# Sending the rows of the maxima from ScalarE's own DMA queue instead of SyncE's, in a decoder layer with two attentions and 14 experts

## The chip, the cores and the metric

One core of a Trainium2 chip runs the whole kernel in one launch. The metric is the time of one execution on the device in microseconds (us). Engines are named as in the profile: PE (TensorE, matrix products), ACT (ScalarE), DVE (VectorE), POOL (GpSimd) and SP (SyncE, which here only issues transfers). PEld is the weight load of PE. SPq and ACTq are the streams of instructions in which SP and ACT issue their transfers; in the rows of the DMA views, q1 is the queue of the transfers that SP issues and q10 that of those that ACT issues. Both are carried by the same 16 DMA engines.

## What is computed

The input x is 2 x 1024 tokens of 256 numbers; ctx is 2 x 77 tokens of 256. Cut to what matters:

```python
x = x + self_attn(layernorm(x))          # causal, 16 heads of 16, one shared key and value head
x = x + cross_attn(layernorm(x), ctx)    # 16 heads of 16, 77 keys
x = x + moe(layernorm(x))                # 14 experts, top 2 of each token
# in both attentions:
att = softmax(q @ k.T * 0.25)            # per head
y = att @ v
```

## The kernel before

**Tiles.** The 2048 tokens are 16 tiles of 128 queries. The list `items` has 32 entries n: the 16 tiles in self-attention (n = 0 to 15, kind "S"), then the same 16 in cross-attention (n = 16 to 31, kind "X"). For every tile the kernel first finds, per query and head, the largest score, and then computes the scores again, transposed, with that maximum already taken off, so that the exponential can be taken straight from PSUM.

**The way of a maximum.** For tile n, PE computes the scores (step "max", line 1255, with a mask at line 1258), DVE reduces them to the negated maximum (line 973), and POOL splits that number into three bf16 parts (step "mp", lines 628 to 632, tile `MP`: 128 queries by 3 parts by 16 heads). PE turns `MP` (step "mt", line 1263), ACT copies the turned parts from PSUM to `MT` (line 750, 48 partitions by 128 queries, one of four buffers), and then a transfer of 12 KB moves them to their place: three rows, 96 to 98, of `QT` (line 487). `QT` is the moving operand of the second pass: rows 0 to 95 hold six parts of the query of each head, rows 96 to 98 the three parts of its maximum. The second pass (step "st", line 1276 in self-attention, line 1283 in cross-attention) multiplies 99 rows, and waits before its first unit of tile n until that transfer has landed (semaphore `mrows`, line 1269). ACT takes the exponential of every unit (line 758), and PE multiplies the result with the values (step "pv", lines 1294 and 1299). A unit is four heads by 128 keys; three PSUM banks hold units that wait for ACT. The output then goes through a copy of ACT ("yf", line 765), a turn on PE (line 1307), a division on DVE (lines 990 and 991), a second turn and copy (lines 1313 and 771), a product with the output weights ("proj", line 1322) and an addition to x on DVE (line 999).

**The order of the work.** A function `schedule()` gives every step of every tile a due time and sorts the steps; the five engines' programs each walk this one list and take the steps that are theirs, in its order. An engine never changes that order: what stands behind a wait waits as well.

**What SP issues, in that order.** Besides the 32 transfers of maxima ("mt", lines 483 to 487), SP's program holds the writes of a chunk of query parts to DRAM ("qw", line 491, two per chunk of four tiles), their reads back into `QT` ("rd", line 498, three per chunk: 768, 512 and 256 KB), and from the end of self-attention on the loads of the experts' weights ("load", lines 512 and 514, two of 512 KB per expert). Each waits on the semaphore of what it sends or overwrites: "mt" on ACT's copy (`mt_ready`), "qw" on POOL's split, "rd" on the writes having landed, "load" on DVE having read the staging buffer empty.

**What ACT does, in that order.** The copies and exponentials named above, the copies of each chunk's preparation (for instance line 714, whose result DVE needs at line 937), from the end of self-attention on the higher halves of the experts' weights ("high", line 801, which waits for the load), and four transfers of the third layer norm (line 778). After the attentions come the router and the experts; ACT's exponentials of the experts and SP's last transfers stand outside the change.

Of the kernel before, what the change touches and what calls it, by code (L numbers as in the profile page):

```python
# [14 lines left out]
P = 128  # L15
# [7 lines left out]
def decoder_layer(nc, x, ctx_in, w_down, w_qup, w_kvup, w_proj, w_qkv, b_qkv, w_out, b_out,  # L23
# [11 lines left out]
    KQ = SPLIT * HD  # L35
# [20 lines left out]
    with ExitStack() as stack:  # L56
# [35 lines left out]
        QT = place([NC, H, CHUNK], BF16)  # L92
# [200 lines left out]
        def where(n):  # L293

            kind, t = items[n]
            return kind, t, t // NT, t % NT, t // 4, (t % 4) * P
# [140 lines left out]
        def slot_of(o):  # L437
            return bank(ring_home[o])
# [32 lines left out]
        @block.sync  # L471
        def _(sp):
            for c in range(NC):
                sp.dma_start(X[:, 4 * c:4 * c + 4, :],
                             x[c // 2, (c % 2) * CHUNK:(c % 2 + 1) * CHUNK].rearrange("(n p) d -> p n d", p=P)).then_inc(x_loaded[c], 16)
                if c == 1:
                    sp.wait_ge(x_loaded[0], 16)
            for b in range(B):
                sp.dma_start(CX[:, b, :], ctx_in[b]).then_inc(ctx_loaded, 16)
            for q in credited:  # L480
                sp.sem_inc(q, CREDIT)
            for kind, n, k in order:
                if kind == "mt":
                    what, t, b, i, c, col = where(n)

                    sp.wait_ge(mt_ready, n + 1)
                    sp.dma_start(QT[KQ:KQ + 3, c, :, col:col + P], MT[:, n % 4, :]).then_inc(mrows[n % 4], 16)
                elif kind == "qw":

                    sp.wait_ge(split_ready, 2 * n + k + 1)  # L490
                    sp.dma_start(QS[n][:, k * P:(k + 1) * P, :].rearrange("r p t -> p r t"),
                                 SPL[:, n % 2, :, k, :]).then_inc(qs_written[n % 2], 16)
                elif kind == "rd":

                    sp.wait_ge(qs_written[n % 2], 32 * (n // 2 + 1))
                    parts = QS[n].rearrange("r (d h) t -> (r d) (h t)", d=HD)
                    for row, count in ((0, 3), (3, 2), (5, 1)):
                        sp.dma_start(QT[row * HD:(row + count) * HD, preps[n][1], :, :].rearrange("p h t -> p (h t)"),
                                     parts[0:count * HD, :]).then_inc(qt_loaded[n], 16)
                elif kind == "load":  # L500
                    slot_, a = ROUNDS[n]
                    if use(n) > 0:
                        sp.wait_ge(raw_low[a], use(n))
                    elif a == 0:

                        sp.wait_ge(st_full, unit_at[(number[("S", N - 1)], 4 * quads(N - 1) - 1)] + 1)
                    elif a == 1:
                        sp.wait_ge(ring_full, full_at[("xt", 2 * NC - 1, 1)])
                    else:
                        sp.wait_ge(pv_done, len(quad_at))  # L510
                        sp.wait_ge(yf_turned, 2 * N)
                    sp.dma_start(STAGES[a][:, 0:WPE].rearrange("p (c f) -> p c f", c=C),
                                 w1[slot_].rearrange("(c p) f -> p c f", p=P)).then_inc(raw_loaded[a], 16)
                    sp.dma_start(STAGES[a][:, WPE:2 * WPE].rearrange("p (c f) -> p c f", c=FC),
                                 w2[slot_].rearrange("(c p) f -> p c f", p=P)).then_inc(raw_loaded[a], 16)

            sp.wait_ge(inverted, 1)
            sp.dma_start(b2all[:], b2.rearrange("e d -> (e d)").partition_broadcast(P).rearrange("p (e d) -> p e d", e=E)
                         ).then_inc(b2_loaded, 16)


            def back(g):
                return slice(g * (N // GROUPS), (g + 1) * (N // GROUPS))

            for a in range(2):
                sp.wait_ge(ys_stored[a], 16 * ((NX + 1 - a) // 2))
            for g in range(GROUPS):
                sp.dma_start(RET[:, 0, back(g), :],
                             YD[0:N * P].rearrange("(p n) d -> p n d", n=N)[:, back(g), :]).then_inc(returned[g], 16)
            for g in range(GROUPS):  # L530
                if g < BY_POOL:
                    sp.wait_ge(fin_pool, g + 1)
                else:
                    sp.wait_ge(fin_ready, g - BY_POOL + 1)
                sp.dma_start(out.rearrange("b (n p) d -> p (b n) d", p=P)[:, back(g), :],
                             FINAL[:, back(g), :]).then_inc(stored, 16)
            sp.wait_ge(stored, 16 * GROUPS)
# [127 lines left out]
        def _(act):  # L665
# [24 lines left out]
            for o in order:  # L690
# [54 lines left out]
                elif kind == "mt":  # L745
                    full(o)

                    if n >= 4:
                        act.wait_ge(mrows[n % 4], 16 * (n // 4))
                    nc.scalar.copy(MT[:, n % 4, :], slot_of(o).bitcast(BF16)[0:3 * H, 0:P]).then_inc(mt_ready, 1)  # L750
                elif kind == "st":
                    q = unit_at[(n, k)]
                    rows = P if items[n][0] == "S" else S
                    act.wait_ge(st_full, q + 1)

                    if q >= RING:
                        act.wait_ge(pv_done, (q - RING) // 4 + 1)
                    nc.scalar.activation(PRING[q % RING][0:rows], bank(q % RING_AT)[0:rows], ACT.Exp,  # L758
                                         scale=SCALE).then_inc(p_ready, 1)
                elif kind == "yf":  # L760
                    act.wait_ge(pv_done, quad_at[(n, quads(n) - 1)] + 1)

                    if n >= 2:
                        act.wait_ge(yf_turned, n - 1)
                    nc.scalar.copy(YF[:, n % 2, :], bank(PV_BANK)).then_inc(yf_ready, 1)
                elif kind == "yt":
                    act.wait_ge(yn_transposed, n + 1)

                    if n >= 2:
                        act.wait_ge(proj_done, n - 1)  # L770
                    nc.scalar.copy(YT[:, n % 2, :, :], slot_of(o)[:, 0:D].rearrange("p (c t) -> p c t", c=C)).then_inc(yt_ready, 1)
                elif kind == "rx":
                    full(o)
                    nc.scalar.copy(XT[:, :, k * 2 * P:(k + 1) * 2 * P],
                                   slot_of(o).rearrange("p (c t) -> p c t", c=C)).then_inc(xt3_ready, 1)
                elif kind == "xd":
                    act.wait_ge(x3_ready, 4 * n + 4)
                    act.dma_start(XD.rearrange("(p n) d -> p n d", n=N)[:, 4 * n:4 * n + 4, :],
                                  XN3[:, 4 * n:4 * n + 4, :]).then_inc(x3_stored, 16)
                elif kind == "ex":  # L780
                    act.wait_ge(lg_ready, n + 1)
                    nc.scalar.activation(ex[:, 4 * n:4 * n + 4, :], lg[:, 4 * n:4 * n + 4, :], ACT.Exp).then_inc(ex_ready, 1)
                elif kind == "high":
                    slot_, a = ROUNDS[n]
                    act.wait_ge(raw_loaded[a], 32 * (use(n) + 1))
                    if k == 0:

                        if slot_ < 8:
                            act.wait_ge(st_full, unit_at[(number[("X", 4 * (slot_ // 2) + 3)], 3)] + 1)
                        elif slot_ == 8:  # L790
                            act.wait_ge(st_full, unit_at[(number[("S", N - 1)], 4 * quads(N - 1) - 1)] + 1)
                        elif slot_ == 9:
                            act.wait_ge(raw_low[0], USES[0])
                        elif slot_ == 10:
                            act.wait_ge(ring_full, full_at[("q", 2 * NC - 1, 1)])
                        elif slot_ == 11:
                            act.wait_ge(x1_ready, N)
                        else:
                            act.wait_ge(qs_written[0], 32 * NC)
                            act.wait_ge(qs_written[1], 32 * NC)  # L800
                    ins = nc.scalar.activation(W16[:, slot_, k, 0, :], STAGES[a].rearrange("p (m x) -> p m x", m=2)[:, k, :],
                                               ACT.Copy, scale=UP)
                    ins.then_inc(raw_high[a], 1)
# [659 lines left out]
```

## Time and profile before

| | |
|---|---|
| median of 3 runs | 763.79 us (761.27 to 765.95) |
| the profiled execution | 770.21 us, of which its span, from first to last instruction, 768.2 us |
| mean granted clock of PE in it | 0.878 of full speed |
| busy in the span | PE 597.9 us (78%), DVE 453.9 (59%), ACT 389.9 (51%), POOL 212.7 (28%) |

Self-attention lies at about 50 to 405 us of the span, cross-attention at 405 to 548, the router at 548 to 582, the experts at 582 to 735 and the last sums after that. A row of the timeline gives the start in us, the duration in us, the engine, the line, the operation, out<-in with the shape, the count, and in brackets how long the engine had been idle before and what ended that. Rows of SPq and ACTq are the issuing of a transfer, not the transfer.

### The profile page before, as it was taken

What the parts mean: (1) busy time and instruction counts of PE and PEld (TensorE: products, weight loads), DVE (VectorE), ACT (ScalarE), POOL (GpSimd) and SP (SyncE); (2) the same over time, 40 slices, a digit from 0 to 9 for tenths busy, and PEclk for the clock granted to TensorE, in tenths of its full rate; (3) what the DMA queues carried; (4) which work ended last, traced back from release to release, by engine and by line L of the source; (5) the groups of instructions that cost most, each with busy time, mean ns of one, the idle gap of its engine ahead of it and who ended that gap; (6) DMA issues with size and microseconds to landing.
All of it is one profiled execution on the core that took longest, in us unless ns stands there. A gap on an engine that the chain in (4) does not pass through costs nothing.

```text
span 768.2 us, 14211 instructions
## 1 busy us (share of the span) xinstructions
PE 597.9 (78%) x4867; PEld 353.4 (46%) x4867; DVE 453.9 (59%) x870; ACT 389.9 (51%) x860; POOL 212.7 (28%) x330
## 2 busy tenths in 40 slices
PE   3568988998889888889895976888534999999910
PEld 1243433433243343333333765777433777777700
DVE  2566755857355766776233656656775555555558
ACT  1304545655646555564675654646421776766600
POOL 2300004010020000012441443222002576766532
PEclk9867999999999999999999769567855999999965
DMA  6550000006033000001557258343203222222263
GB/s 209 123 125 2 2 1 1 2 1 124 1 73 52 2 1 2 1 2 37 108 125 160 85 177 214 122 139 113 82 29 131 70 91 85 89 86 84 70 232 116
DMA packets 34112, 60.90 MB, mean 79 GB/s; under 512 B 4996, under 2 KB 23853, under 8 KB 33148
## 3 DMA queue, kind: packets, MB, share of 16 engines
q1 hardware_dynamic: 26144, 42.24, 21.6%
q0 software_dynamic: 4320, 11.80, 5.1%
q10 hardware_dynamic: 3580, 5.96, 2.1%
q8 instruction: 41, 0.67, 0.4%
q14 instruction: 27, 0.22, 0.1%
HBM read 43.21 MB, written 16.38 MB: 78 GB/s over the span
## 4 chain that ended last, share of the span: by engine, by line
PE 53%; DVE 20%; DMA 14%; issue 6%; POOL 4%; ACT 2%; ACTq 1%; SPq 0%; DVEq 0%; POOLq 0%
PE ps L1255 9%; PE ps L1294 8%; PE ps L1276 6%; DVE nmx L973 5%; PE ps L1391 5%; DMA XN<-by_token,index 5%; PE ps L1322 3%; DVE nm L973 3%; PE ps L1404 3%; DVE BIGBUF L1147 3%; PE ps L1258 2%; DMA BIGBUF<-in_L_ffn_w_dram 2%; PE ps L1279 2%; DMA BIGBUF<-MT 2%; DMA BIGBUF<-query_parts 2%
## 5 line engine op out<-in xcount | busy, mean ns | idle before, releaser
L758 ACT ACTIVATE ARENA<-ps 128x512 f32<-128x512 f32 (+1 forms) x264 | 151.6, 598 | 98.7 <-PE ps L1276 50.3
L973 DVE TENSOR_REDUCE nmx<-ps 128x2 f32<-128x1024 f32 (+3 forms) x108 | 126.2, 1182 | 70.3 <-PE ps L1258 35.5
L1255 PE MATMUL ps<-BIGBUF 96*128 96x512 bf16 (+3 forms) x384 | 104.7, 346 | 26.9 <-DVE nmx L973 8.2
L973 DVE TENSOR_REDUCE nm<-ps 128x12 f32<-128x924 f32 (+4 forms) x76 | 74.0, 987 | 67.6 <-PE ps L1255 34.6
L1276 PE MATMUL ps<-BIGBUF 99*128 99x512 bf16 x288 | 105.0, 393 | 0.3 <-ACT ARENA L758 0.3
L628 POOL CAST MP<-nm 128x16 bf16<-128x16 f32 x32 | 12.7, 398 | 276.2 <-DVE scratch L982 151.8
L1294 PE MATMUL ps<-ARENA,XN 128*32 128x512 f32 x432 | 78.8, 617 | 0.5 <-ACT ARENA L758 0.2
L1255 PEld LDWEIGHTS ps<-BIGBUF 96*128 96x128 bf16 x384 | 37.1, 103 | 82.0 <-DVE nmx L973 21.5
L1391 PE MATMUL ps<-XN,BIGBUF 128*128 128x128 f16 x1080 | 69.8, 223 | 3.5 <-issue 1.9
L1391 PEld LDWEIGHTS ps<-XN,BIGBUF 128*128 x1080 | 65.6, 100 | 6.0 <-issue 3.1
L643 POOL DMA_INDIRECT by_choice<-XN,dest x45 | 52.5, 1167 | 36.5 <-DVE XN L1120 36.2
L758 ACT ACTIVATE STG<-ps 128x512 f32<-128x512 f32 (+1 forms) x88 | 50.8, 598 | 22.9 <-PE ps L1276 14.5
L650 POOL DMA_INDIRECT XN<-by_token,index x45 | 43.9, 975 | 47.4 <-DVE index L1073 26.3
L1116 DVE SCALAR_TENSOR_TENSOR XN<-ps,ARENA 128x256 f32<-128x256 f32 x45 | 19.1, 425 | 56.7 <-PE ps L1407 50.0
L828 ACT ACTIVATE XT<-ps,b1T 128x128 f32<-128x128 f32 x180 | 51.5, 369 | 0.0
L1258 PE MATMUL ps<-mask_ts,identb 128*128 128x128 bf16 x256 | 51.4, 233 | 0.0
L1276 PEld LDWEIGHTS ps<-BIGBUF 99*128 99x128 bf16 x288 | 27.7, 100 | 49.3 <-ACT ARENA L758 24.3
L1404 PE MATMUL ps<-BIGBUF,XT 128*128 x120 | 40.6, 379 | 0.0
L1294 PE MATMUL ps<-STG,XN 128*32 128x512 f32 x144 | 40.4, 640 | 0.0
L1283 PE MATMUL ps<-BIGBUF,KTBUF 99*77 99x128 bf16 x256 | 31.2, 260 | 9.6 <-DMA BIGBUF<-MT 9.6
L1407 PE MATMUL ps<-BIGBUF,XT 128*128 x120 | 32.7, 273 | 0.0
L608 POOL CAST BIGBUF<-BIGBUF 128x512 bf16<-128x512 f32 x16 | 9.9, 618 | 78.4 <-DVE BIGBUF L941 47.2
(219 smaller groups left out, 1083.0 us busy)
## 6 DMA issues: line engine op xcount, KB each, us to landing
BIGBUF<-in_L_ffn_w_dram SPq DMA_DIRECT2D x14, 512.0 KB, 5.2
query_parts<-BIGBUF SPq DMA_DIRECT2D x16, 384.0 KB, 2.5
BIGBUF<-query_parts SPq DMA_DIRECT2D x8, 768.0 KB, 7.8
XN<-in_L_ffn_w_dram SPq DMA_DIRECT2D x12, 512.0 KB, 5.3
BIGBUF<-query_parts SPq DMA_DIRECT2D x8, 512.0 KB, 10.0
X<-in_x_dram SPq DMA_DIRECT2D x4, 512.0 KB, 5.4
BIGBUF<-query_parts SPq DMA_DIRECT2D x8, 256.0 KB, 11.6
by_token<-XN ACTq DMA_DIRECT2D x4, 512.0 KB, 2.9
```

The source lines that it names most:

```text
L643: nc.gpsimd.indirect_dma_start(YD, bass.IndirectOffsetOnAxis(dest[:, j:j + 1], 0), YS[:, j % 2, :], None).then_inc(ys_stored[j % 2], 16)
L650: nc.gpsimd.indirect_dma_start(XG[:, j % 2, :], None, XD, bass.IndirectOffsetOnAxis(index[:, j:j + 1], 0)).then_inc(xg_loaded[j % 2], 16)
L758: nc.scalar.activation(PRING[q % RING][0:rows], bank(q % RING_AT)[0:rows], ACT.Exp, scale=SCALE).then_inc(p_ready, 1)
L828: ins = nc.scalar.activation(HF[:, c % 2, f * P:(f + 1) * P], bank(2 + c % 2)[:, f * P:(f + 1) * P], ACT.Gelu, bias=b1T[:, f, bass.ds(ex_, ...
L973: ins = nc.vector.tensor_reduce(dst.rearrange("p (a h) -> p a h", a=width), ps[:, ring_home[o]:ring_home[o] + width, 0:nh * ns].rearrange( ...
L1255: ins = mm(o_[:, a * ns:(a + 1) * ns], QT[0:KQ, c, h, col:col + P], keys, start=a == 0, stop=not diag and a == nh - 1, skip_group_check=True)
L1258: ins = mm(o_[:, (a + 1) * ns - P:(a + 1) * ns], identb[:], mask_ts[:], start=False, stop=a == nh - 1, skip_group_check=True)
L1276: ins = mm(o_, KT[0:KM, b, j * P:(j + 1) * P], QT[0:KM, c, g * HG:(g + 1) * HG, col:col + P], start=True, stop=j < i)
L1294: ins = mm(bank(PV_BANK)[32 * g:32 * g + 32, :], VX[:, b * NT + k, :], PRING[(q + g) % RING], start=k == 0, stop=k == i)
L1391: ins = mm(bank(2 + c % 2)[:, f * P:(f + 1) * P], first_weights(ex_, f, k, a), X16[:, c % 2, b, k, :], start=f == 0 and q == 0 and k == 0, ...
L1404: mm(bank(4 + c % 2).rearrange("p (h d) -> p h d", h=2), H16[c % 3][:, 0, f * P:(f + 1) * P], second_weights(ex_, f, True), start=f == 0, ...
L1407: ins = mm(bank(4 + c % 2)[:, 0:D], H16[c % 3][:, 1, f * P:(f + 1) * P], second_weights(ex_, f, False), start=False, stop=f == FC - 1, ski ...
```

## The change

The three rows of a tile are sent by ACT. In ACT's program the transfer stands right behind the copy that it sends, with a wait for that copy's own semaphore; in SP's program the step "mt" is gone, with its wait. Nothing else differs: the same transfer, to the same place, with the same semaphore for PE.

```diff
@@ SP
             for kind, n, k in order:
-                if kind == "mt":
-                    what, t, b, i, c, col = where(n)
-
-                    sp.wait_ge(mt_ready, n + 1)
-                    sp.dma_start(QT[KQ:KQ + 3, c, :, col:col + P], MT[:, n % 4, :]).then_inc(mrows[n % 4], 16)
-                elif kind == "qw":
+                if kind == "qw":
@@ ACT
                     if n >= 4:
                         act.wait_ge(mrows[n % 4], 16 * (n // 4))
                     nc.scalar.copy(MT[:, n % 4, :], slot_of(o).bitcast(BF16)[0:3 * H, 0:P]).then_inc(mt_ready, 1)
+                    what, t, b, i, c, col = where(n)
+                    act.wait_ge(mt_ready, n + 1)
+                    act.dma_start(QT[KQ:KQ + 3, c, :, col:col + P], MT[:, n % 4, :]).then_inc(mrows[n % 4], 16)
```

## Rows read from the trace of the kernel before

**Rows 1.** The page's costliest groups: busy us, mean ns | idle before it and its cause
```profile
L1276 PE MATMUL ps<-BIGBUF 99*128 99x512 bf16 x288 | 105.0, 393 | 0.3 <-ACT ARENA L758 0.3
...
L1283 PE MATMUL ps<-BIGBUF,KTBUF 99*77 99x128 bf16 x256 | 31.2, 260 | 9.6 <-DMA BIGBUF<-MT 9.6
```

**Rows 2.** Waits of SP's queue: us in total, times, longest us
```profile
SPq L487 <- ACT MT L750: 274.3, 29, 29.5
```

**Rows 3.** Timeline of all engines, 395 to 428 us
```profile
406.18 0.44 SPq L512 DMA_DIRECT2D BIGBUF<-in_L_ffn_w_dram  x1
...
407.16 1.44 SPq L498 DMA_DIRECT2D BIGBUF<-query_parts  x3
...
409.13 0.26 ACT L750 COPY MT<-ps 48x128 bf16<-48x128 bf16 x1 [0.35 <-PE ps L1263]
...
409.41 7.87 SPq L487 DMA_DIRECT2D BIGBUF<-MT  x2
...
416.60 0.66 PE L1307 MATMUL ps<-ident,STG 128*128 128x128 f32 x4 [1.36 <-ACT MT L750]
...
422.71 0.65 PE L1283 MATMUL ps<-BIGBUF,KTBUF 99*77 99x128 bf16 x4 [5.45 <-DMA BIGBUF<-MT]
```

**Rows 4.** Timeline of all engines, 473 to 482 us
```profile
479.00 0.65 PE L1283 MATMUL ps<-BIGBUF,KTBUF 99*77 99x128 bf16 x4 [4.16 <-DMA BIGBUF<-MT]
...
479.77 1.06 ACT L801 ACTIVATE BIGBUF<-BIGBUF 128x1024 f16<-128x1024 f32 x1 [6.32 <-DMA BIGBUF<-in_L_ffn_w_dram]
...
481.36 0.43 PE L1299 MATMUL ps<-ARENA,XN 77*32 77x128 f32 x2 [1.03 <-ACT STG L758]
```

**Rows 5.** Issues of lines 487 and 845: ns min/median/max, first and last start
```profile
L487 SPq DMA_DIRECT2D BIGBUF<-MT x32: 698/730/1382, 50.4 to 528.7; - x32
...
L845 ACTq DMA_DIRECT2D BIGBUF<-by_choice x8: 352/476/759, 736.7 to 740.4; - x8
```

**Rows 6.** Timeline of ACT around two copies to MT in self-attention
```profile
102.62 0.26 ACT L750 COPY MT<-ps 48x128 bf16<-48x128 bf16 x1 [1.07 <-PE ps L1263]
...
102.95 0.60 ACT L758 ACTIVATE ARENA<-ps 128x512 f32<-128x512 f32 x1
...
106.11 1.08 ACT L758 ACTIVATE ARENA<-ps 128x512 f32<-128x512 f32 x2 [2.57 <-PE ps L1276]
...
267.75 0.60 ACT L758 ACTIVATE ARENA<-ps 128x512 f32<-128x512 f32 x1 [0.67 <-PE ps L1276]
```

**Rows 7.** Timeline of all engines, 445 to 449 us
```profile
445.59 0.24 ACT L750 COPY MT<-ps 48x128 bf16<-48x128 bf16 x1
...
447.88 0.75 DVE L937 SCALAR_TENSOR_TENSOR BIGBUF<-ps,bqc,BIGBUF 128x512 f32<-128x512 f32 x1 [1.93 <-ACT BIGBUF L714]
...
448.69 0.69 PE L1307 MATMUL ps<-ident,STG 128*128 128x128 f32 x2 [1.67 <-DVE BIGBUF L937]
```

**Rows 8.** DMA view, 412.5 to 413.5 and 420.5 to 421.5: packets, MB, engines' share
```profile
q1 hardware_dynamic: 10, 0.16, 101.0%
...
q1 hardware_dynamic: 66, 0.02, 16.1%
```

**Rows 9.** ACT's issue; DMA view, 474.8 to 475.3 and 475.3 to 475.8
```profile
468.99 0.36 ACTq L778 DMA_DIRECT2D by_token<-XN  x1
...
q10 hardware_dynamic: 13, 0.05, 27.4%
...
q10 hardware_dynamic: 33, 0.14, 70.7%
...
q1 hardware_dynamic: 39, 0.04, 23.2%
```

**Rows 10.** Timeline of SP, 424 to 550 us
```profile
455.90 0.73 SPq L487 DMA_DIRECT2D BIGBUF<-MT  x1
...
456.67 0.49 SPq L491 DMA_DIRECT2D query_parts<-BIGBUF  x1
```

**Rows 11.** DMA view, 457 to 461 us
```profile
q1 hardware_dynamic: 1329, 1.34, 98.3%
```

## The prediction

> **What bounds the kernel now.** I read the page's groups first, then who waits for the moved transfer, then the timeline at the places where somebody does. In self-attention PE runs with next to no idle time that it owes to ACT: the groups give the second pass 105.0 us of work after 0.3 us of waiting for exponentials, and the same step of cross-attention 9.6 us of waiting, all of it for the transfer of maxima [rows 1]. SP's queue waited 274.3 us for ACT's copies [rows 2], but that is idle time of an engine that only issues; it matters only where something stands behind it. So the change can give time back in two places, both in cross-attention; the other 30 of the 32 transfers land before PE asks.
>
> Place A is tile 18. Its copy ends at 409.13 + 0.26 = 409.39, SP issues the rows at 409.41 and PE, free since 416.60 + 0.66 = 417.26, gets them at 422.71 after 5.45 us of idleness [rows 3] (the row of 409.41 merges this issue with the next one). The rows stood in SP's queue behind a load of 1 MB from 406.18 and reads of query parts, 1.5 MB, from 407.16 [rows 3]. Place B is tile 24: PE starts at 479.00 after 4.16 us, again for rows of maxima that came behind loads [rows 4].
>
> **What the change removes: SP's waits and issues.** 32 waits and 32 issues of 0.73 us go from SP. What stood behind them on SP: the load at 406.18 and the reads at 407.16, which can go up to 0.73 us earlier, and that moves the tail of the same transfers at place A; I take 0.5. Further on, an issue of 0.73 us at 455.90 stands ahead of a write of query parts at 456.67 [rows 10], whose landing releases reads and then the load that ACT waits for at 479.77. That write could go out about 1.8 us earlier at most, an estimate from its predecessor's issue. It would gain nothing if the engines are full, and q1's packets fill 98.3% of them from 457 to 461 [rows 11]. Price 0 to 1.8; I take 0.
>
> **What it adds: 32 waits and issues on ACT.** ACT's next instruction now stands behind the end of the copy, the signal, and the issue. The signal took 0.02 us to SP (409.39 to 409.41 [rows 3]). The issue of this shape took 0.73 us on SP (up to 1.38 at its longest), and ACT's own issues take 0.35 to 0.76 [rows 5], so I take 0.73. From the copy's start that is 0.26 + 0.02 + 0.73 = 1.0 us, against 0.33 from 102.62 to 102.95 now [rows 6], or about half of it where ACT runs without a gap: some 0.7 to 0.85 us more per copy. Queued behind it are ACT's next exponential, and behind that PE's "pv", or the unit of "st" that wants the bank three units later. Upper end, all 32 on the path: 32 x 0.85 = 27 us. Lower end 0; below that it can't go, since an added instruction makes nothing on ACT earlier.
>
> Where in between is read copy by copy from ACT's timeline. In 21 of 32, ACT then waits for PE longer than 0.85 us within one to four instructions, like the 2.57 us before 106.11 [rows 6]: hidden there. In five tiles of self-attention the wait is 0.67 to 0.73 (the shortest stands at 267.75 [rows 6]), which leaves 0.1 to 0.2 us each, and since PE nowhere waits for ACT there, most of that goes too. Three copies (tiles 16 to 18) lie ahead of the stall at place A, which swallows them. Three are left. Tile 22: the copy at 445.59 is followed by ACT work up to the copy of query parts, DVE waited 1.93 us for that one until 447.88 and PE 1.67 us for DVE until 448.69 [rows 7]. The 0.85 us go straight through. For tile 21 I take 0.3, for tile 30 with the five small ones 0.3. Sum 0.85 + 0.3 + 0.3 = 1.45 us, between 0 and about 3, and 27 as the outer bound. The cover is gone if PE and DVE get faster; then every copy would cost its 0.85.
>
> **What it moves: the rows to another queue.** At place B nothing follows from it. Even with the rows there, ACT is held at 479.77 by the load of weights (6.32 us), the exponential of the tile before stands behind that on ACT, and PE's "pv" waits for it until 481.36 [rows 4]. The stall changes its name from rows to exponentials; price 0.
>
> At place A the price lies between 0 and 5.45 us (all of the stall). The trace of before shows no transfer of ACT's queue of this size beside such a backlog, so I work from the nearest rows. First, the reads are few and big packets: 10 packets with 0.16 MB in one us fill all 16 engines (101.0%), so one takes 1.6 us; the rows of maxima run on few engines, 66 small packets at 16.1% of 16, which is 2.6 engines [rows 8]. A tile's 48 packets are thus some 16 on each of three engines, and each of those has six big packets of the reads (96 packets over 16 engines). Second, where both queues had work, their packets alternated one to one: 33 of q10 and 39 of q1 in half a us [rows 9]. By that, six of the sixteen small packets pass between the big ones, the other ten when the last big one has begun rather than ended: one big packet saved, 1.6 us, and with the 0.5 from SP 2.1 us. Third, against it: that same transfer of ACT was issued at 468.99 behind SP's backlog and its first packets ran at 474.8 [rows 9], so it was held nearly 6 us; if the rows of tile 18 are held so, only the 0.5 is left. I take 1.5, nearer to the alternation.
>
> The Trainium skill, "DMA: Bandwidth & Descriptors", section "Queues, rings and completion order", has the engines go round the queues by whole packets of typically 9 to 17 descriptors. By that, all sixteen descriptors of a tile would pass in one turn, soon after 411, and the whole stall would go. The trace's one-to-one counts speak for smaller turns. The same page, section "Issuing engines are not separate DMA queues", says that issuing from several engines saves only the sequencer's time; by that the transfers interleave and place A keeps most of its stall, as the held transfer suggests.
>
> **Sum.** -1.5 (A) + 0 (B) + 1.45 (ACT) = -0.05 us. The profiled execution took 770.21 us, 6.4 above the median of 763.79; on the median the forecast is 763.7, no difference that can be measured. About 1% (7.6 us) is what a measurement of this kernel can tell from no change.
>
> **The rivals.**
> 1. *The rows pass the backlog whole* (one turn on the engines, as above): place A gives all 5.45, and 5.45 - 1.45 = 4.0 us are left: 759.8. For it: only three engines and 48 small packets. Against it: the alternation and the held transfer [rows 9].
> 2. *The transfer is hidden behind the reads anyway*: A gives nothing, ACT's issues cost their 1.45: 765.2. For it: the held transfer. Against it: the backlog that held that one was larger, since loads came after the reads.
> 3. *ACT's issue becomes the wait* (slower): the exponential behind the copy starts 0.85 us later, and PE's next product needs it. Price: the 11 copies with less than 0.85 us of idleness behind them, 11 x 0.85 = 9.4, with nothing gained at A: 773.1. It decides from the point where the delay outlasts the lead that exponentials have over PE; that lead is at least as long as ACT's idleness behind the copy. For it: ACT issues in its one stream of instructions. Against it: 0.3 us of PE's waiting for ACT in the second pass [rows 1], so there is a lead.
>
> **How the numbers follow.** Forecast 0.43, rival 1 0.25, rival 2 0.20, rival 3 0.12. The range 758.5 to 768.5 holds the first three with the 0.3% by which runs differ, and leaves out most of rival 3. The forecast's own range is 762 to 766. Faster by over 1% (under 756.2) would need all of A and B at no cost on ACT: 0.04. Slower by over 1% (over 771.4) is rival 3 and worse: 0.10. Within 1%: 0.86.
>
> **What would show it.** In the changed kernel's profile, line 1283's waiting for rows of maxima should fall from 9.6 us to about 6 to 8 if the alternation is right, to near 0 with rival 1. The row at place A shows which: PE's idleness there was 5.45. Near 479, PE's waiting should turn into waiting for ACT's exponentials. ACT's issues should last about 0.73 us each, with the next activation about 1.0 us after the copy's start; PE's waiting for ACT at line 1276 should stay under 2 us. The forecast is wrong if the issues on ACT last several us behind a backlog, if line 1276 gathers 5 us or more of waiting for ACT, or if cross-attention shortens by over 4 us.

## Result, and the profile after

The changed kernel takes 771.79 us (median of 7 executions, 765.85 to 773.88) against 762.43 us (761.27 to 765.95) of the kernel before: ratio 1.0103, with an interval of 1.0067 to 1.0139. It is slower, by some 9 us if the medians are compared and by some 8 us by the ratio; the forecast was 763.7 us, with a range that ended at 768.5.

The execution of before that [rows 1 to 11] come from took 770.21 us, well above its median. A second profile of the same kernel, taken with the experiments ("before, again" below), took 762.37 us; where the two traces are compared in time, that second one is used. The profiled execution of after took 772.93 us.

In the page's groups of after, lines are numbered 2 to 5 lower than before (1276 is 1274, 1283 is 1281, the copy's line 750 is 745; ACT's new issue is line 748):

```profile
L1274 PE MATMUL ps<-BIGBUF 99*128 99x512 bf16 x288 | 105.2, 394 | 4.7 <-DMA BIGBUF<-MT 4.5
...
L1281 PE MATMUL ps<-BIGBUF,KTBUF 99*77 99x128 bf16 x256 | 29.4, 248 | 6.2 <-DMA BIGBUF<-MT 6.2
```

Beside [rows 1] the second line came out inside the forecast (9.6 us became 6.2, and 6 to 8 had been named), though not for the reason that was forecast, as the rows of places A and B show below. The first line is the surprise. The second pass of self-attention, which waited 0.3 us before and for exponentials, now waits 4.5 us for rows of maxima. All of it is one wait. The timeline of ACT, then of PE, around tile 15, the last tile of self-attention:

```profile
369.37 0.26 ACT L745 COPY MT<-ps 48x128 bf16<-48x128 bf16 x1 [1.16 <-PE ps L1261]
369.66 0.73 ACTq L748 DMA_DIRECT2D BIGBUF<-MT  x1
370.49 1.60 ACT L756 ACTIVATE ARENA<-ps 128x512 f32<-128x512 f32 x3 [0.86 <-PE ps L1274]
...
379.41 0.61 PE L1274 MATMUL ps<-BIGBUF 99*128 99x512 bf16 x1 [4.45 <-DMA BIGBUF<-MT]
379.81 3.62 PE L1198 MATMUL ps<-XT,BIGBUF 128*128 128x512 f32 x4
```

ACT does what it should: it issues 0.29 us after the copy's start, in 0.73 us. But the 12 KB then take until 379.37. The chain of after has that transfer as one piece:

```profile
369.66 9.70 DMA BIGBUF<-MT
```

Why it takes 9.7 us is seen in SP's timeline. First before (the profile of the prediction), then after, the same stretch:

```profile
368.06 0.73 SPq L487 DMA_DIRECT2D BIGBUF<-MT  x1
368.84 1.35 SPq L498 DMA_DIRECT2D BIGBUF<-query_parts  x3
```

```profile
367.23 1.25 SPq L493 DMA_DIRECT2D BIGBUF<-query_parts  x3
```

In the list of steps, the rows of tile 15 stand just ahead of the reads of chunk 4, 1.5 MB of query parts. Before, SP waited there for ACT's copy, sent the rows, and then the reads. The change took the rows out of SP's program, and the wait with them. SP now sends the reads as soon as they are allowed, 2.43 us ahead of the rows instead of 0.78 us behind them. The DMA view of after, 369 to 370, 376 to 377 and 377 to 378 us (q1 is SP's queue, q10 ACT's; packets, MB, share of 16 engines), shows what happens to rows that come second:

```profile
q1 hardware_dynamic: 18, 0.29, 182.0%
...
q1 hardware_dynamic: 25, 0.16, 106.6%
q10 hardware_dynamic: 34, 0.01, 7.2%
...
q10 hardware_dynamic: 17, 0.00, 4.8%
```

Up to 376 q10 has no packet at all; its 51 packets come when the reads are all but done.

The stall costs more than its 4.45 us. Windows of after, with PE's busy time (count) and weight loads, then DVE, ACT and POOL, and the granted clock:

```profile
369.40:374.90 5.50, 5.50 (x35) 2.07 (x34) 1.38 (x4) 4.08 (x9) 3.34 (x5) 1.00 0.98 146
374.90:379.40 4.50, 0.06 (x1) 0.00 (x0) 0.00 (x0) 0.80 (x2) 0.00 (x0) 0.82 0.54 97
379.40:382.00 2.60, 2.59 (x4) 1.37 (x5) 0.00 (x0) 0.60 (x1) 0.00 (x0) 0.50 0.00 0
382.00:385.00 3.00, 3.00 (x11) 0.35 (x9) 0.75 (x1) 1.17 (x2) 0.00 (x0) 0.56 0.00 0
385.00:388.00 3.00, 3.00 (x16) 1.54 (x12) 0.02 (x1) 1.76 (x4) 1.77 (x2) 1.00 0.06 22
```

After an idle stretch of 4.5 us PE comes back at a granted clock of 0.50, the level of 1.2 GHz, and stays there for most of 5.6 us. The four products of line 1198 in the row above take 3.62 us; those of the same step (line 1200) take 1.88 us in the second profile of before. From tile 15's copy to tile 16's, after takes 39.0 us with PE busy for 32.87; the second profile of before 31.9 us with 30.23. So 4.45 us of standing still and 2.64 us of running slower make the 7.1 us that this one tile loses. The two whole windows:

```profile
sum 39.00, PE 32.87 PEld 12.02 DVE 8.53 ACT 23.54 POOL 13.60; mean PE 3.65 PEld 1.33 DVE 0.95 ACT 2.62 POOL 1.51
```

```profile
sum 31.90, PE 30.23 PEld 11.40 DVE 8.53 ACT 23.54 POOL 13.60; mean PE 6.05 PEld 2.28 DVE 1.71 ACT 4.71 POOL 2.72
```

At the two places of the prediction, the timeline of after (place A at 429.38, place B at 484.66 and 489.54, tile 22's chain at 457.50):

```profile
429.38 0.65 PE L1281 MATMUL ps<-BIGBUF,KTBUF 99*77 99x128 bf16 x4 [5.44 <-DMA BIGBUF<-MT]
...
457.50 1.11 PE L1305 MATMUL ps<-ident,STG 128*128 128x128 f32 x4 [2.65 <-DVE BIGBUF L935]
...
484.66 0.42 PE L1281 MATMUL ps<-BIGBUF,KTBUF 99*77 99x128 bf16 x4 [0.80 <-DMA BIGBUF<-MT]
...
489.54 0.43 PE L1297 MATMUL ps<-ARENA,XN 77*32 77x128 f32 x2 [4.08 <-ACT STG L756]
```

Place A waits 5.44 us, where it waited 5.45 [rows 3]. Place B has swapped names: rows of maxima 0.80 (4.16 before), exponentials 4.08 (1.03 before) [rows 4]. So the 6.2 us of line 1281 are 5.44 + 0.80: all of the fall from 9.6 is the swap at place B.

### The profile page after: what moved, and what is told of

It is laid out like the page before. It is cut to its first block, busy times and chain, and to the rows that moved or that the text cites. A ratio compares the mean times of both kernels' runs of the same rounds, so it can differ in the third digit from the quotient of the medians.

```text
span 771.0 us, 14211 instructions
## 1 busy us (share of the span) xinstructions
PE 595.8 (77%) x4867; PEld 349.7 (45%) x4867; DVE 453.6 (59%) x870; ACT 390.4 (51%) x860; POOL 211.6 (27%) x330
## 4 chain that ended last, share of the span: by engine, by line
PE 50%; DVE 20%; DMA 16%; issue 6%; POOL 4%; ACT 2%; ACTq 1%; SPq 1%; DVEq 0%; POOLq 0%
PE ps L1253 9%; PE ps L1292 8%; DMA XN<-by_token,index 6%; PE ps L1274 6%; DVE nmx L971 5%; PE ps L1389 4%; DMA BIGBUF<-MT 3%; PE ps L1320 3%; DVE nm L971 3%; DVE BIGBUF L1145 3%; PE ps L1402 2%; PE ps L1198 2%; DMA BIGBUF<-in_L_ffn_w_dram 2%; PE ps L1256 2%; POOL by_choice L638 2%
## 5 line engine op out<-in xcount | busy, mean ns | idle before, releaser
L1281 PE MATMUL ps<-BIGBUF,KTBUF 99*77 99x128 bf16 x256 | 29.4, 248 | 6.2 <-DMA BIGBUF<-MT 6.2
```

## The experiments

The first theory, called "order": the whole cost is the lost order of tile 15's rows and chunk 4's reads. Its rivals: "issue", ACT's 32 issues and waits cost it; "queue", rows on ACT's queue are slower wherever SP's transfers run. All kernels were timed in five rounds against the kernel before on the same chip, except the first, which is a single execution. Diffs are against the changed kernel unless they say otherwise.

**Before, again.** The kernel before, unchanged, for a second profile.

> The kernel before once more, for a second profiled execution. The first one took 770.2 us where the median is 762.8: if that execution was an outlier late in cross-attention, tiles 27 to 31 (copy to copy) take 24 to 25 us here, not 27.1, and the stalls at tiles 18 and 24 stay (5.4 and 4.2 us).

It took 762.37 us. Its stalls at the two places:

```profile
422.04 0.65 PE L1283 MATMUL ps<-BIGBUF,KTBUF 99*77 99x128 bf16 x4 [4.21 <-DMA BIGBUF<-MT]
...
477.71 0.65 PE L1283 MATMUL ps<-BIGBUF,KTBUF 99*77 99x128 bf16 x4 [3.85 <-DMA BIGBUF<-MT]
480.19 0.43 PE L1299 MATMUL ps<-ARENA,XN 77*32 77x128 f32 x2 [1.15 <-ACT STG L758]
```

Both places stand here too, a little smaller than in [rows 3, 4], so the prediction's places were no freak of one execution. That first execution was unusual late in cross-attention, as the expectation supposed: the stretch that took 27.1 us there (501.27 to 528.39, copy to copy) takes 23.5 here (497.58 to 521.11), where 24 to 25 were expected. From tile 27's copy to tile 31's it is 29.2 us against 35.2, with PE busy for 24.54 us against 30.31 at a granted clock of 0.88 against 0.72; that is 6.0 of the 8 us.

**Tile 15 back.** ACT sends 31 tiles, SP the rows of tile 15, in the old place of its program.

```diff
-                if kind == "qw":
+                if kind == "mt" and n == 15:
+                    what, t, b, i, c, col = where(n)
+                    sp.wait_ge(mt_ready, n + 1)
+                    sp.dma_start(QT[KQ:KQ + 3, c, :, col:col + P], MT[:, n % 4, :]).then_inc(mrows[n % 4], 16)
+                elif kind == "qw":
...
+                    if n != 15:
...
```

> 31 of the 32 transfers by ACT, tile 15's again by SP in its old place ahead of the reads of chunk 4. Theory order (the reads now overtake the rows of tile 15, which cost 5.5 us there): PE's wait of 4.45 us in line 'st' of tile 15 goes, and of the 9.4 us that the change cost some 5.5 come back: about 766.3 where before is 762.4, ratio 1.005. Rival issue (32 issues on ACT's stream, some 0.3 us each): one issue less, ratio stays at 1.010. Rival queue (ACT's queue is served later than SP's whatever the order): only tile 15 is taken out of it, so it too gives 1.005, and e3 tells it from order.

762.7 us, ratio 0.9999 (0.9963 to 1.0035). One of 32 transfers put back, and the whole loss is gone, more than the part that "order" had expected (1.005); the other 31 stay with ACT and cost nothing that can be measured.

**Tile 15 alone.** The reverse: SP sends 31 tiles as before, ACT only tile 15 (the same edit with `n != 15` on SP and `n == 15` on ACT).

> Only tile 15's transfer by ACT, the other 31 by SP as before. Order: the stall of 4.45 us (5.5 with what follows) comes with this one alone: ratio 1.007, about 768. Issue: 0.3 us, ratio 1.000. Queue: as order, 1.007.

769.39 us, ratio 1.0099 (1.0063 to 1.0135): the loss of the whole change, from one transfer. The trace has the same wait:

```profile
377.99 0.61 PE L1279 MATMUL ps<-BIGBUF 99*128 99x512 bf16 x1 [4.33 <-DMA BIGBUF<-MT]
```

"Order" had said 1.007, which lies inside the interval. Its size was taken from the idle time, without all of the slower clock behind it.

**Reads wait.** All 32 by ACT, as in the change; SP only gets its brake back, a wait for tile 15's rows to land ahead of chunk 4's reads.

```diff
-                if kind == "qw":
+                if kind == "mt" and n == 15:
+                    sp.wait_ge(mrows[n % 4], 16 * (n // 4 + 1))
+                elif kind == "qw":
```

> All 32 transfers by ACT as in the changed kernel; SP waits in tile 15's old place until its rows have landed, and only then issues the reads of chunk 4. Order: no stall at tile 15, ratio 1.005 as in e1. Queue: the rows still land some 10 us after their issue, the stall stays and the ratio with it, 1.010. Issue: 1.010.

761.64 us, ratio 0.9981 (0.9947 to 1.0015), with no wait on rows at tile 15. ACT's issue and SP's reads, which wait for the rows to have landed:

```profile
366.15 0.73 ACTq L750 DMA_DIRECT2D BIGBUF<-MT  x1
...
368.39 1.74 SPq L495 DMA_DIRECT2D BIGBUF<-query_parts  x3
```

With nothing issued ahead of them, the same rows on the same queue land within 2.24 us, not 9.70. It isn't ACT's queue as such, and it isn't ACT's time: all rows are on q10 and all issues on ACT here. What differs from the changed kernel is what SP may send first.

**Cross-attention only.** Tiles 16 to 31 by ACT, 0 to 15 by SP as before (the same edit with `n < 16` and `n >= 16`).

> Tiles 16 to 31 (cross-attention) by ACT, 0 to 15 by SP as before. Order: no stall at tile 15; what is left is ACT's issues in cross-attention, 1 to 1.5 us, and no gain at tile 18: ratio 1.002. Issue: half of 9.4 us, ratio 1.006.

763.08 us, ratio 0.9998 (0.9968 to 1.0027). Every copy to which the prediction gave a price of its own above 0.1 us (tiles 21, 22 and 30) is in this half. With this, "issue" and "queue" have fallen as causes of the 9 us.

The next question was whether the same knowledge takes the old stalls away: in place A, too, a tile's rows stand behind 1.5 MB of reads.

**Rows first.** As "reads wait", and the reads of chunk 6 also wait for the rows of tile 18.

```diff
                     sp.wait_ge(qs_written[n % 2], 32 * (n // 2 + 1))
+                    if n == 6:
+                        sp.wait_ge(mrows[18 % 4], 16 * (18 // 4 + 1))
```

> As e3, and SP also holds the reads of chunk 6 until tile 18's rows have landed. Order (a queue's reads, once issued, hold back every row issued later, on either queue): the stall of 5.5 us at tile 18 goes too, and nobody needs those reads for 30 us: 761.6 - 5.5 = 756, ratio 0.992. Rival (the place is bound by the reads or the load itself): the reads start later by 3 us and the time stays at e3's, ratio 0.998.

758.1 us, ratio 0.9949 (0.9922 to 0.9975); the expected 0.992 lies just outside. The stall at tile 18 is gone. A smaller one has come at tile 19, whose rows now stand behind the later reads:

```profile
428.19 0.42 PE L1285 MATMUL ps<-BIGBUF,KTBUF 99*77 99x128 bf16 x4 [2.18 <-DMA BIGBUF<-MT]
```

**Rows and load first.** As "rows first", and the reads of chunk 7 are given a later due time, behind the load of expert 5.

```diff
-                    put += [(q + d * f + 0.02, (what, m, k)) for d, what, k in chain]
+                    put += [(q + d * f + (0.47 if (m, what) == (7, "rd") else 0.02), (what, m, k)) for d, what, k in chain]
```

> As e5, and the reads of chunk 7 are issued after the load of the next expert's weights, no longer ahead of it. Order: that load no longer stands behind 1.5 MB, ACT's wait of 6 us near tile 24 shrinks by some 4 us: about 752, ratio 0.987. Rival: PE soon waits for something else there (the maxima of tile 28 for those reads): ratio as e5.

758.04 us, ratio 0.9931 (0.9905 to 0.9958): faster than before, but the step from 0.9949 is inside both intervals, and the 0.987 that was hoped for lies outside. ACT's wait for the load near tile 24, 6.31 us in "rows first", is gone, as "order" expected. But tile 24's rows, issued at 459.66, now stand behind that load (458.37) and the reads (459.30), take 14.82 us to land, and leave PE a wait of 2.59 us.

**Small reads.** The changed kernel with its old order; each read of query parts goes as four transfers along the heads, so that a packet has 4 KB and not 16.

```diff
-                        sp.dma_start(QT[row * HD:(row + count) * HD, preps[n][1], :, :].rearrange("p h t -> p (h t)"),
-                                     parts[0:count * HD, :]).then_inc(qt_loaded[n], 16)
+                        for g in range(4):
+                            sp.dma_start(QT[row * HD:(row + count) * HD, preps[n][1], 4 * g:4 * g + 4, :].rearrange("p h t -> p (h t)"),
+                                         parts[0:count * HD, 4 * g * CHUNK:(4 * g + 4) * CHUNK]).then_inc(qt_loaded[n], 16)
...
-                        pe.wait_ge(qt_loaded[prep_at[(what, c)]], 48)
+                        pe.wait_ge(qt_loaded[prep_at[(what, c)]], 4 * 48)
```

> The changed kernel with each read of query parts cut into four along the heads: 4 KB packets where there were 16 KB. Packet size (ACT's rows wait because each turn of the queues costs a packet of 1.6 us): the rows pass between smaller packets, the stalls at tiles 15 and 18 fall from 4.5 and 5.4 us below 1.5 each, ratio 1.010 - 0.010 = 1.000. Rival hold (rows issued after the reads wait for all of them, whatever their packets): stalls stay within 1 us, ratio 1.010, unless the reads as a whole get faster.

761.0 us, ratio 0.9967 (0.9937 to 0.9996). Tile 15's stall is down to 0.22 us although the order is still the wrong one. ACT issued the rows at 366.04; the DMA view, 369 to 370 and 370 to 371 us:

```profile
q10 hardware_dynamic: 12, 0.00, 2.0%
...
q1 hardware_dynamic: 70, 0.20, 103.9%
...
q10 hardware_dynamic: 31, 0.01, 5.7%
```

Here the rows pass while the reads go on, their first packets over 3 us after the issue (over 6 us with 16 KB). At place A 3.25 us of waiting are left, where under 1.5 had been expected.

That the packets' size does it is not shown, and place A speaks against it. The split changed a second thing: SP now issues twelve reads in some 6 us, not three in 1.25 us, so at tile 15 only five of them stood ahead of the rows. SP's timeline of this run, around tile 15 and at place A, and the chain's piece for tile 18's rows, issued at 407.74:

```profile
363.60 6.18 SPq L494 DMA_DIRECT2D BIGBUF<-query_parts  x12
...
404.91 5.81 SPq L494 DMA_DIRECT2D BIGBUF<-query_parts  x12
...
407.74 10.26 DMA BIGBUF<-MT
```

At place A a load of 1 MB and six of the reads stood ahead, and with 4 KB packets, too, the first packets of the rows came some 7 us after the issue. The DMA view from the rows' issue to just before their first packet: the changed kernel at tile 15 (369.66 to 376.45), then this run at tile 15 (366.04 to 369.75) and at place A (407.74 to 414.8):

```profile
q1 hardware_dynamic: 95, 1.10, 99.8%
...
q1 hardware_dynamic: 199, 0.59, 100.9%
...
q1 hardware_dynamic: 634, 1.39, 102.8%
```

What SP had issued before the rows, less what q1 had carried by then, is an estimate of 1.16, 0.55 and 1.30 MB. In these three cases the rows waited for about as much as stood ahead of them, whatever the packets' size, which is nearer to the rival "hold". It is no rule: at tile 24 of the changed kernel, by the same count, the rows' first packet came when 0.9 of 2.1 MB were still to go. No run varies the packets' size alone.

**Before, with small reads.** The same split in the kernel before, rows on SP's queue.

> The kernel before with its reads in 4 KB pieces; the rows stay on SP's queue. If it is the packets' size that lets rows of another queue pass, it can't help rows on the reads' own queue: the stalls at tiles 18 and 24 stay at 4 to 5 us and the ratio is 1.000. If smaller reads are simply faster, the stalls fall to about 3 us here too, the ratio is 0.997 as with the changed kernel and small reads, and then the move itself has gained nothing.

758.66 us, ratio 0.9966 (0.9943 to 0.9988). Neither expectation came whole. The stalls stay, as the first said; SP issues the rows behind all twelve pieces here:

```profile
416.96 0.65 PE L1284 MATMUL ps<-BIGBUF,KTBUF 99*77 99x128 bf16 x4 [5.58 <-DMA BIGBUF<-MT]
```

Yet the ratio is the second's, the same as with ACT's rows. So the gain of some 0.3% by small reads is not in this wait; where it is, no run settles. With small reads, too, the move itself gains nothing that can be measured.

**Rows of tile 19 first**, in two kernels: "rows and load first" with chunk 6's reads waiting for tile 19's rows in place of tile 18's (`if n == 6: sp.wait_ge(mrows[19 % 4], 16 * (19 // 4 + 1))`), once with 16 KB packets and once with the small reads.

> All rows by ScalarE; chunk 4's reads wait for tile 15's rows, chunk 6's for tile 19's and chunk 7's go behind load 5; reads in 16 KB packets as in the kernel before. The order theory expects that the wait of 2.2 us ahead of tile 19's matrix products goes, no other of its size comes, and a ratio of 0.990. If the wait only moves (the reads, later by some 12 us, become what POOL's or PE's next step waits for), the ratio stays at 0.993 or rises above it.

> The order theory, with the packet size beside it: chunk 4's reads wait for tile 15's rows, chunk 6's for tile 19's, chunk 7's go behind load 5, and all reads go in 4 KB pieces. It expects no PE wait on MT's rows above 1.5 us in the cross-attention and a ratio to the kernel before of 0.988. If packet size adds nothing once the order is right, the same ratio as the kernel with the order alone (0.990). If the end is set by the exponentials instead, 0.993 or more, with waits on STG where the waits on MT were.

766.38 us, ratio 1.0052 (1.0032 to 1.0073), and with small reads 759.93 us, 0.998 (0.9954 to 1.0006): both theories of a gain missed, and what came is the other one, that the wait only moves. The timeline of the 16 KB kernel shows the price, SP's rows first, then ACT's and PE's:

```profile
420.41 1.25 SPq L497 DMA_DIRECT2D BIGBUF<-query_parts  x3
...
422.52 0.49 SPq L513 DMA_DIRECT2D BIGBUF<-in_L_ffn_w_dram  x1
...
436.79 1.06 ACT L803 ACTIVATE BIGBUF<-BIGBUF 128x1024 f16<-128x1024 f32 x1 [7.21 <-DMA BIGBUF<-in_L_ffn_w_dram]
...
438.05 2.08 PE L1324 MATMUL ps<-wout,YT 128*128 128x256 f32 x4 [6.60 <-ACT MT L749]
```

The wait for tile 19's rows put the reads at 420.41, and the load right behind them lands only at 436.76. ACT needs that load for a step of the experts, has tile 21's copy queued behind it, and so PE stands for 6.60 us. With small reads the same wait is 6.97 us. The wait at tile 19 was 2.18 us in "rows first". The brake was too long, and the next thing in SP's line paid.

**Before, with SP's order alone.** The kernel before, all rows on SP; only two due times change, so that chunk 6's reads stand behind tile 18's rows and chunk 7's behind load 5. The diff is against the kernel before.

```diff
-                    put += [(q + d * f + 0.02, (what, m, k)) for d, what, k in chain]
+                    put += [(q + d * f + {(6, "rd"): 1.1, (7, "rd"): 0.47}.get((m, what), 0.02), (what, m, k)) for d, what, k in chain]
```

> The kernel before, with all rows still on SP's queue; only SP's order is changed: chunk 6's reads stand behind tile 18's rows and chunk 7's reads behind load 5. If order alone makes the gain of the kernel that does the same with ScalarE's rows (0.993), this one comes out at 0.993 too, with the wait of 4 to 5 us ahead of tile 18's matrix products gone, and the move to ScalarE is worth nothing by itself. If ScalarE's queue is needed for the gain (rows that stand behind no load and no read of SP), the ratio stays at 0.997 or above, with new waits on MT's rows at tile 19, whose rows SP issues behind the 16 KB reads.

755.51 us, ratio 0.990 (0.9864 to 0.9936), the fastest of all. SP's timeline, and the group of cross-attention's second pass:

```profile
409.47 0.73 SPq L487 DMA_DIRECT2D BIGBUF<-MT  x1
410.25 2.47 SPq L498 DMA_DIRECT2D BIGBUF<-query_parts  x3
415.80 0.73 SPq L487 DMA_DIRECT2D BIGBUF<-MT  x1
...
L1283 PE MATMUL ps<-BIGBUF,KTBUF 99*77 99x128 bf16 x256 | 28.3, 242 | 5.1 <-DMA BIGBUF<-MT 5.1
```

The rows go at the time at which they went before, now ahead of the reads, and place A has no wait left. Tile 19's rows go at 415.80, behind the reads, and PE waits only 0.36 us for them. The 5.1 us that stay are place B (4.74) and these 0.36. From tile 18's copy to tile 21's this kernel takes 18.12 us, the second profile of before 24.85 us:

```profile
409.19:427.31 18.12, 13.74 (x228) 11.35 (x229) 11.41 (x29) 12.35 (x25) 4.37 (x13) 1.00 0.87 188
...
409.32:434.17 24.85, 16.69 (x226) 13.63 (x226) 11.39 (x28) 12.34 (x24) 4.38 (x13) 0.79 0.59 134
```

These 6.7 us are most of the 7.5 us between the two spans, and 2.95 of them are PE's slower clock; what the later due time of chunk 7 adds isn't told apart. So order makes the gain, and ScalarE's queue isn't needed for it: beside the 0.9931 of "rows and load first", which has ACT's rows in nearly this order (there the reads also wait for the rows to land), the intervals just overlap, and the sign is against the move.

## Why the prediction was wrong

**The step that failed** is "what the change removes". It listed what stood behind SP's waits (the load at 406.18, the reads at 407.16, the write at 456.67), looked at three places, and asked at each only how much earlier these could go; earlier counted as a gain of 0 to 1.8 us. That SP's wait was also a brake, which let a small urgent transfer go ahead of 1.5 MB that nobody needed yet, was not weighed anywhere. At tile 15 that brake was what kept the stall away. The row of 368.06 in the trace of before showed it: rows, then reads 0.78 us later. The sentence "the other 30 of the 32 transfers land before PE asks" took the landing times of before as they stood, and one of the 30 held only because of the wait that was to go. Putting back that transfer, or that wait, gives 0.9999 and 0.9981; the missing term is some 7 us, 4.45 of idle time and 2.64 of slower clock.

**Place A** was forecast to give 1.5 us and gave none (5.45 and 5.44): rival 2's reading. The step behind it, that packets of the two queues alternate one to one, fails for these transfers. The reads' 16 KB packets went on for more than 6 us at tile 15 while q10 had its 51 packets to send and sent none. In [rows 9] both queues had small packets. The held transfer in the same rows, nearly 6 us, was the better witness, and the prediction had leaned away from it. The price of the whole stall was also put too low, at its 5.45 us of idle time: where SP's order removes it, 6.7 us go by the two profiles, 2.95 of them PE's slower clock.

The Trainium skill, "DMA: Bandwidth & Descriptors", section "Queues, rings and completion order", says that an engine drains a whole packet of typically 9 to 17 descriptors from one queue before it turns to the next. The prediction applied that to the rows alone; applied to the reads, whose three transfers are six descriptors on an engine, it lets all six go ahead in one turn. The run with 16 KB agrees with that reading. The one with 4 KB does not at place A: there q1 ran 634 packets, some 40 on each of 16 engines, between the rows' issue and their first packet, more than two turns of 17 (the section's ceiling is 64). Neither shows where a turn ends. Its section "Issuing engines are not separate DMA queues" agrees with place A, where the change of queue gave nothing.

**Place B** came as forecast: its stall changed its name from rows to exponentials, at no gain, with ACT held by the load.

**ACT's issues** were put at 1.45 us. Their length (0.73) was right, and so was the delay behind a copy: 1.12 us from the copy's start at tile 15, where 1.0 was forecast. Tile 22's chain grew by 0.98 us (1.67 to 2.65), where 0.85 was forecast; it is 2.65 or 2.66 also in "tile 15 back", "reads wait" and "cross-attention only", and 1.67 in the second profile of before. On the whole, though, "reads wait" has all these issues and comes out at 0.9981; its interval ends 1.1 us above the kernel before. The term is not to be told from nothing, and rival 3, which would have had it at 9.4 us, falls.

**The tests that it named** were the wrong ones. Issues on ACT that last long, line 1276 waiting for ACT, a shorter cross-attention: none of the three came, and the forecast was still wrong, because none looked at the transfers of self-attention. The sign named for the alternation, 6 to 8 us at line 1283, was met by luck: by the prediction's own prices the swap at place B takes 9.6 to about 5.4 and the alternation's 1.5 us that to about 4; what came is 5.44 + 0.80, with nothing gained at place A. The outcome lies beyond the range's end, close to rival 3's 773.1 but by another mechanism.

**What stays open.** The two profiles differ by 10.6 us, of which tile 15 explains 7.1. The rest lies in cross-attention (from tile 16's copy to tile 27's 92.9 us against 90.4, and on to tile 31's 31.2 against 29.2). But "reads wait", which is no slower than before, takes 92.2 and 32.5 there. Single profiles differ by that much, so nothing is read from it; the interval of the ratio (5 to 11 us) holds 7.1.

## What to carry to other kernels

When a wait or an issue is taken off an in-order queue, ask not only what can now go earlier, but what can now go *ahead* of something that it used to follow: look up each bulk transfer that stands right behind the removed step, and who needs the small one. Order small urgent transfers against bulk ones by hand; two due times were worth 1% here, nearly all of it by the profile at the one place of tile 18, and a second issuing engine nothing. A wait that serves as such a brake must be the shortest that does it, because everything behind it in that queue pays too, as the brake of one tile more showed (1.0052).

## What the runs showed of the hardware that was not expected

A transfer of 12 KB on an idle queue took 9.7 us to land with 1.5 MB issued ahead of it on another queue, and at most 2.24 us with nothing ahead. Its first packet came over 6 us after its issue. With 4 KB packets in place of 16 KB it came over 3 us after the issue at tile 15 and some 7 us after it at place A, in these three cases in step with the bytes that stood ahead and not with the size of the packets. A stall of PE of 4.45 us cost 7.1 us, since PE came back at a granted clock of 0.50 and had its full clock only some 5 us later. Place A has the same tail: in the second profile of before, after its 4.21 us of idle time, the granted clock is 0.50 for 5 us.

```profile
422.00:424.50 2.50, 2.46 (x36) 2.22 (x40) 1.51 (x3) 1.19 (x2) 0.95 (x1) 0.50 0.00 0
424.50:427.00 2.50, 2.50 (x29) 1.80 (x22) 0.99 (x7) 1.10 (x3) 0.80 (x4) 0.50 0.46 87
```

In the fastest kernel, which has no stall there, the whole stretch from 409.19 to 427.31 is granted 1.00 (its row stands with that experiment).
